# Embedding gathers joined with four convolution blocks in one unrolled software pipeline

**Profiler page.** How to read it: one execution, slowest core, us unless ns; L and a number is a source line. 1 busy time by engine, 2 the same in 40 slices (tenths; PEclk the granted TensorE clock), 3 DMA queues, 4 the chain that set the end, 5 groups by cost and what they waited for, 6 DMA issues and landing times. The chain is left out here.

```text
span 1862.5 us, 24054 instructions
## 1 busy us (share of the span) xinstructions
PE 1414.2 (76%) x7660; PEld 1029.6 (55%) x7660; DVE 1094.1 (59%) x2346; ACT 787.9 (42%) x1510; POOL 1033.9 (56%) x764
## 2 busy tenths in 40 slices
PE   2359999999985899486579884677875229999993
PEld 2236666676663444354446663576765217777773
DVE  3268888888853897588823332488887403333331
ACT  0026666666664776231523231344544113333331
POOL 6728888888873222000058886000744746777887
PEclk9669999999997998699779997699988559999997
DMA  8996000000000011300045453010211225554332
GB/s 70 52 141 103 0 0 0 0 0 0 0 0 0 29 51 57 70 1 1 0 109 95 82 95 64 22 35 23 87 47 42 67 72 88 81 82 74 65 59 24
DMA packets 169228, 87.95 MB, mean 47 GB/s; under 512 B 45733, under 2 KB 161730, under 8 KB 169154
## 3 DMA queue, kind: packets, MB, share of 16 engines
q1 hardware_dynamic: 128706, 57.26, 13.7%
q0 software_dynamic: 40448, 29.78, 13.7%
HBM read 41.83 MB, written 47.99 MB: 48 GB/s over the span
## 5 line engine op out<-in xcount | busy, mean ns | idle before, releaser
L339 DVE SCALAR_TENSOR_TENSOR cnx_y<-top_hT,tok_cw,cnx_y 128x1012 f32<-128x1012 f32 (+2 forms) x192 | 282.6, 1472 | 31.9 <-issue 24.1
L2285 POOL DMA_INDIRECT out_dram<-mo_yo,mo_ids x160 | 249.1, 1557 | 93.1 <-issue 50.0
L1804 POOL DMA_INDIRECT table<-att_rows,att_sloti x128 | 128.5, 1004 | 225.0 <-DVE att_rows L2017 186.9
L2300 ACT ACTIVATE mo_hs<-mo_psh,mo_b 128x512 f32<-128x512 f32 x160 | 110.0, 687 | 185.7 <-PE mo_psh L2352 185.7
L1434 POOL DMA_INDIRECT moe_xg<-xrows,top_idx x64 | 62.1, 970 | 175.9 <-POOLq L42 153.6
L2352 PE MATMUL mo_psh<-mo_xT,mo_w 128*128 128x512 f32 x320 | 146.8, 602 | 7.7 <-issue 3.1
L2363 PE MATMUL mo_pso<-mo_w,mo_hs 128*128 128x128 f32 x1280 | 149.6, 275 | 1.0 <-DVE mo_yo L2320 1.0
L2363 PEld LDWEIGHTS mo_pso<-mo_w,mo_hs 128*128 128x128 f32 x1280 | 146.2, 192 | 1.6 <-DVE mo_yo L2320 1.2
L2316 DVE TENSOR_TENSOR mo_yo<-mo_pso,mo_b 128x512 f32<-128x512 f32 x40 | 27.7, 692 | 183.4 <-DMA out_dram<-mo_yo,mo_ids 153.2
L466 PE MATMUL cnx_pswide<-cnx_yn,cnx_w1c 128*128 128x512 f32 x256 | 124.0, 607 | 3.0 <-ACT cnx_gl L398 2.0
L433 POOL TENSOR_TENSOR cnx_w2s<-tok_w,cnx_gs 128x512 f32<-128x512 f32 x64 | 106.0, 1676 | 28.7 <-DVE cnx_gs L358 28.7
(11 more groups left out here) (406 smaller groups left out, 3245.8 us busy)
## 6 DMA issues: line engine op xcount, KB each, us to landing
table<-cnx_empty SPq DMA_DIRECT2D x8, 1370.0 KB, 24.5
mo_xg<-table SPq DMA_DIRECT2D x40, 274.0 KB, 3.0
moe_w<-L_ffn_w_dram SPq DMA_DIRECT2D x32, 256.0 KB, 3.0
ybuf<-lru_ho SPq DMA_DIRECT2D x8, 512.0 KB, 3.2
xrows<-lru_x SPq DMA_DIRECT2D x8, 512.0 KB, 3.3
att_h<-ybuf SPq DMA_DIRECT2D x8, 512.0 KB, 5.5
out_dram<-att_h SPq DMA_DIRECT2D x8, 512.0 KB, 3.3
mo_w<-L_ffn_W_dram SPq DMA_DIRECT2D x16, 256.0 KB, 3.2
```

Of the source, the lines that this page charges most:

```text
L339: last = dve.scalar_tensor_tensor(dst[:, :, a:b], src[:, :, a + o:b + o], w["cw"][:, i.l, t:t + 1], dst[:, :, a:b], ALU.mult, ALU.add)
L1804: pool.indirect_dma_start(table, bass.IndirectOffsetOnAxis(ap=sloti[:, m % 2, q, t:t + 1], axis=0), rows_out[:, m % 2, t, :], None).then_i ...
L2285: pool.indirect_dma_start(out, bass.IndirectOffsetOnAxis(ap=ids[:, i, t:t + 1], axis=0), yo[:, p.u, t, :], None, bounds_check=T - 1, oob_i ...
L2300: act.activation(hs[:, p.u, m, :], psh[:, m, :], ACT.Gelu, bias=b1[:, p.e, m:m + 1])\
```

**Starting point.**

| quantity | value |
|---|---|
| median of 3 runs | 1866.63 us (1859.12 to 1870.64) |
| profiled execution | 1864.3 us, span 1862.5 us |
| granted TensorE clock, mean of the span | 0.889 |
| first indirect gather starts | 8.5 us |
| first tap, last tap start (L339) | 101.2 us, 529.3 us |
| first norm, last norm start (L366) | 124.2 us, 545.1 us |
| last residual sum of the blocks | inside 560 to 570 us |

**Computes.**

```python
def _grn(x, w, b):
    g = jnp.sqrt(jnp.sum(x * x, axis=1, keepdims=True))
    norm = g / (jnp.mean(g, axis=-1, keepdims=True) + 1e-06)
    return w * (x * norm) + b + x

def _block(x, cw, cb, lg, lb, W1, B1, gw, gb, W2, B2):
    identity = x
    h = jnp.transpose(x, (0, 2, 1))
    h = jax.lax.conv_general_dilated(h, cw, window_strides=(1,), padding=[(3, 3)], feature_group_count=C, ...)
    h = h + cb[None, :, None]
    h = jnp.transpose(h, (0, 2, 1))
    h = _layernorm(h, lg, lb)
    h = jnp.einsum('btc,cd->btd', h, W1) + B1
    h = jax.nn.gelu(h, approximate=False)
    h = _grn(h, gw, gb)
    h = jnp.einsum('btd,dc->btc', h, W2) + B2
    return identity + h

x = emb_table[tokens] + pos_emb[:t][None]
for i in range(DEPTH):
    x = _block(x, conv_w[i], conv_b[i], ln_g[i], ln_b[i], w1[i], b1[i], grn_w[i], grn_b[i], w2[i], b2[i])
```

**Change tried.**

`prepare` and `convnext_blocks` become one stage, `token_blocks`, without a barrier between them and without a hardware loop: 42 steps are written out. In it:

- Gathers of unit n+3, transposes of unit n+2 and its position sum run inside step n. The first taps need only unit 0 and the weights. The recurrence's parameters are loaded during the blocks, and its weight products are made in the last steps.
- VectorE works on two items' taps by turns (taps 0 to 2 of item n, 4 to 6 of item n-1) with one drain for each pair, so three drains in a step in place of six.
- The variances' matmuls take tokens 8p+t (a strided read of `ysq`), so that the factors `rs` lie in the order of tokens; SyncE writes them to DRAM and reads them back broadcast to all partitions into SBUF. The 8 broadcast matmuls (L512) go; the norm reads SBUF.
- The residual sum with its bias is one instruction of VectorE that reads PSUM; ScalarE's copy (L415) and GpSimd's sum (L458) go. The additions of 1e-6 move to ScalarE's bias. The copy of `w1` into `w1c` goes.
- The norm of item n-4, GRN factors of n-5 and narrowing of n-7 run in step n; buffers grow (`y` 5, `gl` 3, `inv` 3).
- The table's fill (8 DMAs, 1370 KB each) moves to the token selection stage.

```diff
@@ -108,86 +108,8 @@
             pool.tensor_tensor(k["cent"][:, :], k["ident"][:, :], k["mean"][:, :], ALU.subtract)
 
 
-def prepare(nc, k, x, emb, pos, hT, w, d, rec, dr):
-
...
@@ -197,32 +119,35 @@
     lg = s.sb("bw_lg", [P, L])
...
-    s_in, s_g, s_mm, s_read = s.sem("bwin"), s.sem("g"), s.sem("mm"), s.sem("bwread")
-    NIN = 10
+    ps_w = ps_wide[:, :].rearrange("p (b n) -> p b n", n=2 * C)
+    s_conv, s_in, s_g, s_mm, s_read = s.sem("cwin"), s.sem("bwin"), s.sem("bwg"), s.sem("bwmm"), s.sem("bwread")
+    NIN = 8
 
     def sync(sp):
+        sp.dma_start(w["cw"][:, :, :], d["conv_w"].rearrange("l c o k -> c l (o k)"), allow_slow_non_contiguous=True)\
+            .then_inc(s_conv, 16)
+        sp.dma_start(w["cb"][:, :], d["conv_b"].rearrange("l c -> c l"), allow_slow_non_contiguous=True).then_inc(s_conv, 16)
         for dst, src in (
+            (lg[:, :], d["ln_g"].rearrange("l c -> c l")),
             (w1r[:, :, :], d["w1"].rearrange("l c n -> c l n")),
-            (w["w2"][:, :, :, :], d["w2"].rearrange("l (h p) c -> p l h c", p=P)),
-            (w["cw"][:, 0:L, :], d["conv_w"].rearrange("l c o k -> c l (o k)")),
-            (w["cb"][:, 0:L], d["conv_b"].rearrange("l c -> c l")),
-            (lg[:, :], d["ln_g"].rearrange("l c -> c l")),
             (lb[:, :], d["ln_b"].rearrange("l c -> c l")),
             (b1[:, :, :], d["b1"].rearrange("l (h p) -> p l h", p=P)),
             (w["gw"][:, :, :], d["grn_w"].rearrange("l (h p) -> p l h", p=P)),
             (gb[:, :, :], d["grn_b"].rearrange("l (h p) -> p l h", p=P)),
             (b2[:, :], d["b2"].rearrange("l c -> c l")),
+            (w["w2"][:, :, :, :], d["w2"].rearrange("l (h p) c -> p l h c", p=P)),
         ):
             sp.dma_start(dst, src, allow_slow_non_contiguous=True).then_inc(s_in, 16)
 
-    def vector(dve):
+    def scalar(act):
+        act.wait_ge(s_conv, 32)
+
+    def gained(dve):
+        dve.wait_ge(s_conv, 32)
         dve.wait_ge(s_in, 16 * NIN)
-
-        dve.memset(w["cw"][:, L, :], 0.0)
-        dve.memset(w["cb"][:, L:L + 1], 0.0)
         dve.tensor_tensor(w1g[:, :, :], w1r[:, :, :], bc(lg[:, :], 2, 2 * C), ALU.mult).then_inc(s_g, 1)
+
+    def folded(dve):
         dve.wait_ge(s_mm, 1)
         dve.tensor_copy(w["w1"][:, :, :], ps_w)
         dve.tensor_tensor(w["b1"][:, :, :], b1[:, :, :],
...
-def convnext_blocks(nc, k, w, hT, table):
+    return {"sync": sync, "scalar": scalar, "gained": gained, "folded": folded, "tensor": tensor}
+
+
+
+def token_blocks(nc, k, x, emb, pos, hT, rows, w, d, rec, dr, inv_dram):
...
     NALL = L * NU
-    LAG = 3
-    NP = NU // 2
     with Stage(nc, "cnx") as s:
-        y = s.sb("y", [P, 2, UNIT])
+        ids = s.sb("ids", [NT, P], I32)
+        idf = s.sb("idf", [NT, P])
+        idx = s.sb("idx", [P, NT], I32)
+        posr = s.sb("posr", [P, 2, C])
+        posT = s.sb("posT", [P, SEQ])
+        y = s.sb("y", [P, 5, UNIT])
         ysq = s.sb("ysq", [P, 2, UNIT])
+        inv = s.sb("inv", [P, 3, UNIT])
         yn = s.sb("yn", [P, 2, UNIT])
-        gl = s.sb("gl", [P, 2, 2, UNIT])
+        gl = s.sb("gl", [P, 3, 2, UNIT])
         junk = s.sb("junk", [P, 2, UB, SEQ], BF16)
-        w1c = s.sb("w1c", [P, 2 * C])
         w2s = s.sb("w2s", [P, 2, 2, UB, C])
-        out = s.sb("out", [P, 2, UNIT])
+        eps = s.sb("eps", [P, 1])
         st = s.sb("st", [P, 2, UT])
         rs = s.sb("rs", [P, 2, UT])
         ss = s.sb("ss", [P, 2, 2, UB])
         g = s.sb("g", [P, 2, 2, UB])
         gm = s.sb("gm", [P, 2, UB])
         gs = s.sb("gs", [P, 2, 2, UB])
-        ps_wide = s.pb("pswide", [P, UNIT])
-        ps_inv = s.pb("psinv", [P, UNIT])
+        ps_c = s.pb("psc", [P, UNIT])
+        ps_w = s.pb("psw", [P, UNIT])
         ps_out = s.pb("psout", [P, UNIT])
-        ps_c = s.pb("psc", [P, UNIT])
-        ps_gm = ps_out[:, 0:UB]
-        S = {n: s.sem(n) for n in ("mid", "conv", "cent", "sq", "stat", "stc", "rs", "inv", "norm", "w1", "gelu", "ss", "g",
-                                   "gm", "sc", "w2s", "w2", "out", "wl")}
-        s_tick = s.sem("tick")
-        CE = CAP1 // P
-        empty = s.sb("empty", [P, CE, ROW1])
-        num = s.sb("num", [P, CE], I32)
-        s_empty, s_fill = s.sem("empty"), s.sem("fill")
+        ps_st = s.pb("psst", [P, 512])
+        ps_gm = s.pb("psgm", [P, 512])
+        ps_pos, ps_ids = ps_c[:, 0:SEQ], ps_c[:, 512:512 + NT]
+        S = {n: s.sem(n) for n in ("ps", "hT", "mid", "conv", "cent", "sq", "stat", "stc", "rs", "norm", "w0", "w1",
+                                   "gelu0", "gelu1", "ss", "g", "gm", "gme", "sc", "w2s", "w2", "res")}
+        s_ids, s_pos, s_idf, s_tr, s_idx = s.sem("idin"), s.sem("posin"), s.sem("idf"), s.sem("tr"), s.sem("idx")
+        s_rows = [s.sem(f"rows{n}") for n in range(NU)]
+        s_wr, s_rd, s_eps = s.sem("wr"), [s.sem(f"rd{n}") for n in range(3)], s.sem("eps")
+        blocks = block_weights(s, k, w, d, ps_w, ps_st[:, 0:32])
+        recurrent = lru_weights(s, k, rec, dr, ps_c)
         block = s.block()
         mid = KC // 2
-
...
+        there = lambda n: 0 <= n < NALL
+        loaded = lambda n: 0 <= n < NU
+        seqs = lambda ap: ap.rearrange("p (b t) -> p b t", t=SEQ)
+        STEPS = range(-3, NALL + 7)
+
+        def unit(n):
+            return hT[:, (n % NU) * UNIT:(n % NU + 1) * UNIT]
 
         @block.sync
         def _(sp):
-            sp.wait_ge(s_empty, 1)
-            for e in range(E1):
-                sp.dma_start(table[e * CAP1:(e + 1) * CAP1, :].rearrange("(t p) c -> p t c", p=P), empty[:, :, :])\
-                    .then_inc(s_fill, 16)
-            sp.wait_ge(s_fill, 16 * E1)
+            sp.dma_start(ids[:, :], x.rearrange("a (b p) -> (a b) p", p=P)).then_inc(s_ids, 16)
+            sp.dma_start(posr[:, :, :], pos[0:SEQ, :].rearrange("(a p) c -> p a c", p=P)).then_inc(s_pos, 16)
+            recurrent["angles_in"](sp)
+            blocks["sync"](sp)
+            for n in range(NALL):
+                sp.wait_ge(S["rs"], n + 1)
+                sp.dma_start(inv_dram[n % 4, :].rearrange("(p t) -> p t", t=UT), rs[:, n % 2, :]).then_inc(s_wr, 16)
+                sp.wait_ge(s_wr, 16 * (n + 1))
+                if n >= 3:
+                    sp.wait_ge(S["norm"], n - 2)
+                sp.dma_start(inv[:, n % 3, :], bc(inv_dram[n % 4, :], 0, P)).then_inc(s_rd[n % 3], 16)
+                recurrent["rest_in"](sp, n - 10)
 
         @block.vector
         def _(dve):
-            def taps(i, some):
-
-                src, dst = seqs(i.unit()), seqs(y[:, i.v, :])
-                for t in some:
+            def position(n):
+                if loaded(n):
+                    dve.wait_ge(S["ps"], n + 1)
+                    dve.tensor_tensor(seqs(unit(n)), seqs(ps_out[:, :]), bc(posT[:, :], 1, UB), ALU.add).then_inc(S["hT"], 1)
+
+            def tap(n, t):
+                if there(n):
+                    src, dst = seqs(unit(n)), seqs(y[:, n % 5, :])
+                    if t == 0:
+                        dve.wait_ge(S["mid"], n + 1)
                     o = t - mid
                     a, b = max(0, -o), SEQ - max(0, o)
                     last = dve.scalar_tensor_tensor(dst[:, :, a:b], src[:, :, a + o:b + o],
-                                                    w["cw"][:, i.l, t:t + 1], dst[:, :, a:b], ALU.mult, ALU.add)
-                    if t < KC - 1:
-                        dve.drain()
-                return last
-
-            def step(j, u):
-                this, norm, last = Item(j, u, 0), Item(j, u, 1), Item(j, u, 3)
-                if last.there:
-
-                    v = last.v
-                    dve.wait_ge(S["gm"], last.n + 1)
-                    dve.tensor_scalar(gm[:, v, :], ps_gm, 1e-6, None, ALU.add)
...
+            def norm(n):
+                if there(n):
+                    dve.wait_ge(s_rd[n % 3], 16 * (n // 3 + 1))
+                    if n >= 2:
+                        dve.wait_ge(S["w1"], n - 1)
+                    dve.tensor_tensor(yn[:, n % 2, :], y[:, n % 5, :], inv[:, n % 3, :], ALU.mult).then_inc(S["norm"], 1)
+
+            def scales(n):
+                if there(n):
+                    v = n % 2
+                    dve.wait_ge(S["gme"], n + 1)
+                    if n >= 2:
+                        dve.wait_ge(S["w2s"], n - 1)
                     dve.reciprocal(gm[:, v, :], gm[:, v, :])
                     dve.drain()
                     dve.tensor_tensor(gs[:, v, :, :], g[:, v, :, :], bc(gm[:, v, :], 1, 2), ALU.mult)
                     dve.drain()
                     for h in range(2):
-                        scaled = dve.tensor_scalar(gs[:, v, h, :], gs[:, v, h, :], w["gw"][:, last.l, h:h + 1], 1.0,
-                                                   ALU.mult, ALU.add)
-                    scaled.then_inc(S["sc"], 1)
-                if this.there:
-                    dve.wait_ge(S["mid"], this.n + 1)
-                    taps(this, [t for t in range(KC) if t != mid]).then_inc(S["conv"], 1)
 ```

(355 more changed lines are left out.)

195 lines of the change are left out of this document (37 added, 158 removed).

**Effect.** The edit hardly moved the run time (-0.48%).

| kernel | median, us | ratio to before, 95% interval |
|---|---|---|
| before | 1867.15 (20 runs) | |
| after | 1858.22 (20 runs) | 0.9952 (0.9938 to 0.9967) |

The change gains 9 us, half a per cent. The profiled execution's span is 1852.5 us (1862.5 before), its mean granted TensorE clock 0.866 (0.889 before).

What follows compares the result with a forecast made beforehand. The prediction took the wait for all eight units (to 101.2 us), then the 13.6 us item period with TensorE busiest, as the bounds. It summed 1866.6 - 60 (front) - 5 (period) + 5 (draining) = 1807 us, range 1780 to 1840.

Steps and rivals of the forecast that it cites:

- TensorE loses the broadcast, 58.2 us over 28 items or 2.1 us a step, and falls from 13.0 to 10.9: Steady steps of the blocks: without the broadcast matmuls TensorE's work falls by 2.1 us a step, from 13.0 to 10.9.
- VectorE as the bound, at 13.4 us a step: Steady steps: VectorE about 13.1 us busy, 13.4 with the rest, against 13.6 before; 0.2 x 26 full steps saves 5 us.
- The front, 60 us: Start of the blocks: first tap near 45 us instead of 101.2, gathers pacing steps to about 107 us; items about 60 us earlier.
- Draining, +5 us: End of the blocks: the deeper pipeline and the factors' trip through DRAM cost some 5 us more.
- The table's fill under the selection stage, 0 us: Token selection stage, DMA share 0.05: the fill moved there should cost nothing.
- The rival to the other side: Steady steps: engines lock together, six taps at 2.05 instead of 1.47 us, 112 us more, 1919 us; slower by over 1% 0.04.

**Why the forecast of 1807 us was wrong.**

**Main cause.** The changed kernel took 1858.2 us, only 9 us less than before, because its variance matmuls load their weights with a stride of eight tokens. Such a load took 335 ns in the median, side by side 192 ns, and a step has 16 of them in the records. With the loads put side by side again and no other edit (the factors then reach the wrong tokens) the kernel took 1782.1 us: the access pattern alone cost 76 us. With the right tokens kept, by letting ScalarE write the squares in the new order, and side-by-side loads it took 1780.1 us. With the strided loads alone put into the kernel before, that one took 1976.4 us (one execution), 109 us more.

**The step that failed: "TensorE loses the broadcast, 58.2 us over 28 items or 2.1 us a step, and falls from 13.0 to 10.9".** The forecast took away the 2.1 us of the broadcast matmuls and priced the variances as before, since their count and size hadn't changed. With side-by-side loads that price was right: a step of TensorE in which no matmul ran at half speed took 11.8 us with 0.7 us of it waiting for VectorE. With the strided loads the variances take 3.73 us in place of 1.84 us. How long a strided step is at full clock is seen in a kernel in which the row of strided loads was split in two around the first widening pair (1837.8 us): 12.75 us. The changed kernel's step is 15.04 us in the steady part, so 2.3 us are left for the clock, an estimate by difference. Behind the row of strided loads the granted clock stood at 0.50 (1.2 GHz), ahead of it at 1.00 (2.4 GHz), and the next widening pair took 3.38 us in place of 1.88 us. The forecast's step was 13.4 us, with VectorE as the bound.

The forecast had no term for the clock at all. The stride isn't the only thing that lowers it: with side-by-side loads it fell too, in 11 of 20 steps (mean 0.92 in the steady part, 0.84 with the stride, 1.00 in the kernel before), which stayed hidden behind VectorE's longer step. What decides the fall stays open.

The Trainium skill, "TensorE: Matmul & The Clock Gate", section "LDWEIGHTS (loading the stationary operand)", states that a load takes about P / 1.2 ns for P columns, by its column count; for 128 columns that is an estimate of 107 ns. The trace disagrees for float32: two loads of 128 columns took 192 ns side by side and 335 ns with the stride, and the measurement decides. The same page, "Part 1: The HAM clock gate", names two states of TensorE's clock, 1.2 and 2.4 GHz; the trace agrees, with stretches at 0.50 and 1.00 of full speed and mixed ones between.

**VectorE as the bound, at 13.4 us a step.** In the changed kernel as it was, TensorE set the step. The engine was named rightly for the kernel with side-by-side loads: there VectorE is busy for 96.5 of 100 us. The size was off: its step is 12.29 us. The forecast added the residual (1.3 us, measured 1.28 us) to 11.8 us of old busy time. Two busy terms came out smaller. The product for the GRN factors (128x8 elements) fell from 941 ns to 168 ns; in the kernel before it ran beside GpSimd's residual sum and ended with it (315.45 to 316.61 us, the sum 314.23 to 316.58 us), and that sum is gone. The addition of 1e-6 (159 ns) moved to ScalarE, which the forecast left out. The idle time was luck: the old step had 1.8 us of it, the forecast took off 0.4 us for the drains, which leaves 1.4 us, and then put 0.3 us without a reason; in the kernel with side-by-side loads next to none was left. The idle time in front of the taps did fall, from 22.1 us for 178 taps to 2.9 us for 114, with two items' taps by turns and half of the drains. The taps themselves didn't get shorter, 1532 ns against 1473 ns.

**The front, 60 us.** The first tap came at 46.6 us (forecast 45 us). But the fifth of the 32 items was normed at 132.7 us, and before at 177.3 us: the lead is 45 us, not 60 us. The first norm came 37 us behind the first tap, in place of 23 us. The longer period (15.01 us over the last 27 steps, 13.62 us before) then ate 38 us of the 45 us.

**Errors that cancel.** The 1782 us of the kernel with side-by-side loads lie inside the stated range of 1780 to 1840 us, but that would have been luck in part: its front gained 45 us where 60 us were forecast, and its period of 12.16 us in place of 13.62 us gained 39 us over 27 steps where 5 us were forecast.

**Draining, +5 us.** This term was nothing: from the last norm to the end of the blocks it was 24.9 us, 25.5 us before; the deeper pipeline and the trip of the factors through DRAM cost nothing to be seen there.

**The table's fill under the selection stage, 0 us.** Right within 1 us: the DMA share of that stage rose from 0.05 to 0.55, and the next stage started 7.1 us earlier than before, with the lead of the blocks at 7.7 us.

**The rival to the other side**, more taps beside GpSimd's work at 2.05 us each, didn't come: the taps took 1397 ns in the mean in the changed kernel, 1473 ns before. The step did get longer, but on another engine.
